# Attention context brought to the output product by transfers instead of turns on TensorE

## Chip, cores, metric

One core of a Trainium2 chip. The time is that of one execution on the device, in microseconds (us): the median of three runs of the kernel before is 952.7.

## The reference

Four batches of 512 tokens, 256 wide. Each goes through a gated block of local attention-free mixing with an MLP, and then a gated block of two mixed multi-head attentions and two of eight experts. The change is in the second block's attention:

```python
q = jnp.einsum('btd,mdhk->mbhtk', n1, mha_wq) + mha_bq[:, None, :, None, :]
kk = jnp.einsum('btd,mdhk->mbhtk', n1, mha_wk) + mha_bk[:, None, :, None, :]
v = jnp.einsum('btd,mdhk->mbhtk', n1, mha_wv) + mha_bv[:, None, :, None, :]
scores = jnp.einsum('mbhtk,mbhsk->mbhts', q, kk) / jnp.sqrt(jnp.float32(KD))
attn = jax.nn.softmax(scores, axis=-1)
ctx = jnp.einsum('mbhts,mbhsk->mbthk', attn, v)
mha_out = jnp.einsum('mbthk,mhkd->mbtd', ctx, mha_wo) + mha_bo[:, None, None, :]
x = x + jnp.einsum('mbtd,bm->btd', mha_out, mha_probs)
n2 = _ln(x, ln2_g, ln2_b)
ffn_probs = jax.nn.softmax(jnp.mean(n2, axis=1) @ ffn_rw + ffn_rb, axis=-1)
```

There are M = 2 attentions of 16 heads, each head 16 wide (KD); all is float32.

## The kernel before

Each engine runs a program of its own, in the order in which it is written, and they meet at semaphores. `batch_row(b, before, after)` holds one batch; parts of the batch before (its experts) and after (its norm, keys, queries, values) are woven into it.

The 32 heads are done in HT = 8 rounds of four (one of each 128-row tile j of the 512 context rows). SyncE stacks the high and low parts of q and k of a round into one of four slots (L433 to L443). TensorE multiplies them once for the maxima (L1300, reduced by VectorE at L980), whose result ScalarE sends back into the slot (L709), and once for the scores (L1316), on which ScalarE takes the exponential (L733). The loop counts steps s, eight a round; the maxima run 12 steps ahead. Products with the values (L1340) gather in bank 6 the 16 context rows and one row of denominators of each of the four heads, 32 rows apart. ScalarE copies that bank to one half of C (L722), TensorE turns it into bank 7, tokens on the rows (L1397), VectorE inverts the denominators (L1033) and multiplies (L1036) into CN. After the last round TensorE turns CN back (L1405), VectorE adds the bias of the values and multiplies by the mix of the two attentions (L1042) into `ctxT`, and TensorE makes the output product (L1416) in 16 matmuls, each two passes in the trace. VectorE adds it to the residual and takes moments (L1048, L800 to L810), GpSimd the root (L535), VectorE the norm (L821, `z_made`), TensorE turns it (L1154), ScalarE applies the affine (L665), and the routing product of the experts follows.

The coming batch's norm is made on VectorE at steps 53 to 56 (L843), its keys and queries are projected at steps 61 to 71 (L1106 from `project_k` and `project_q`), its values after the output product (`project_v`) and its exponentials turned (L1184). `spin` is TensorE work with no use of its result (L1113).

SyncE issues nearly all transfers from one queue in program order; GpSimd and ScalarE have a few.

## Time and profile before

| | |
|---|---|
| median of 3 runs | 952.7 us (951.81 to 952.94) |
| profiled execution | 952.64 us |
| its span | 950.9 us |
| granted TensorE clock, mean | 0.998 |
| TensorE, VectorE, ScalarE, GpSimd busy | 909.1, 630.2, 415.3, 104.6 us |

The span reaches from the first to the last instruction. PE is TensorE, PEld its weight loads, DVE VectorE, ACT ScalarE, POOL GpSimd, SP SyncE; a q behind a name is its queue of transfers. The granted clock is a share of 2.4 GHz. The chain of work is followed back from the last instruction, at each step to what released it, or to the instruction before it on its engine. A matmul in the timeline overlaps the next; in the chain the pieces follow each other, and are taken for durations here.

### The profile page before, as it was taken

The numbers are of one execution on the slowest core, as the hardware profiler recorded it, in microseconds if no ns is written. First come the engines' busy times: TensorE is split into PE (matmuls) and PEld (weight loads), VectorE is DVE, ScalarE is ACT, GpSimd is POOL, SyncE is SP. The second block draws the span as 40 slices with busy tenths as digits, with TensorE's granted clock in tenths as the row PEclk, the third lists the DMA queues.
The fourth block names the chain that finished last, engine by engine and source line by source line (L and its number), as shares of the span: only waits on it lengthen the run. The fifth ranks groups of instructions, "written<-read, shape, count | busy, mean of one in ns | idle before, by whom it ended". The sixth has DMA issues, their size and how long they took to land.

```text
span 950.9 us, 11506 instructions
## 1 busy us (share of the span) xinstructions
PE 909.1 (96%) x4129; PEld 538.5 (57%) x4129; DVE 630.2 (66%) x1277; ACT 415.3 (44%) x789; POOL 104.6 (11%) x108
## 2 busy tenths in 40 slices
PE   8988899999999999999999999999999999999988
PEld 4757445546767545554876645544675754554445
DVE  6766888864735598883762588886473559887221
ACT  3022277772311257776221227777231135767421
POOL 5321000000321000000420100000032100000000
PEclk9999999999999999999999999999999999999999
DMA  8101698502200479712020269750220048870020
GB/s 270 50 1 26 101 108 104 90 2 89 89 0 1 92 101 122 89 46 90 25 66 0 51 95 114 101 90 2 89 90 1 1 95 103 116 91 1 1 88 23
DMA packets 45460, 64.49 MB, mean 68 GB/s; under 512 B 9910, under 2 KB 33884, under 8 KB 45148
## 3 DMA queue, kind: packets, MB, share of 16 engines
q1 hardware_dynamic: 43800, 63.22, 37.6%
q10 hardware_dynamic: 1412, 0.53, 0.2%
q8 instruction: 33, 0.54, 0.2%
q14 instruction: 23, 0.19, 0.1%
...
## 4 chain that ended last, share of the span: by engine, by line
PE 80%; DVE 10%; ACT 4%; SPq 2%; DMA 2%; issue 1%; POOL 0%; DVEq 0%
PE PS L1106 33%; PE PS L1340 13%; PE PS L1300 12%; PE PS L1316 12%; DVE neg_max L980 5%; PE PS L1416 3%; SPq L443 2%; PE PS L1397 2%; PE PS L1193 1%; PE PS L1196 1%; PE PS L1194 1%; PE PS L1154 1%; DMA KS<-k_parts 1%; ACT PROB L733 1%; ACT n2T L665 1%
## 5 line engine op out<-in xcount | busy, mean ns | idle before, releaser
L980 DVE TENSOR_REDUCE neg_max<-PS 128x1 f32<-128x512 f32 x512 | 321.6, 681 | 41.7 <-PE PS L1300 38.6
L733 ACT ACTIVATE PROB<-PS 128x512 f32<-128x512 f32 x512 | 270.2, 602 | 107.4 <-PE PS L1316 106.5
L1300 PE MATMUL PS<-KS,QS 96*128 96x512 f32 x384 | 171.8, 470 | 7.6 <-DMA KS<-k_parts 3.4
L1316 PE MATMUL PS<-QS,KS 98*128 98x512 f32 x384 | 148.2, 403 | 0.8 <-ACT PROB L733 0.8
L1340 PE MATMUL PS<-PROB,V 128*17 128x512 f32 x1024 | 133.8, 598 | 0.0
L1300 PEld LDWEIGHTS PS<-KS,QS 96*128 96x128 f32 x384 | 70.4, 188 | 102.4 <-DVE neg_max L980 77.3
L535 POOL TENSOR_TENSOR rstd<-var_eps,minus_half 128x2 f32<-128x2 f32 (+1 forms) x40 | 32.0, 800 | 654.0 <-DVE var_eps L810 654.0
L1316 PEld LDWEIGHTS PS<-QS,KS 98*128 98x128 f32 x384 | 72.1, 190 | 22.4 <-ACT PROB L733 12.6
L628 ACT ACTIVATE geluT<-PS 128x512 f32<-128x512 f32 x32 | 19.1, 598 | 104.9 <-PE PS L1106 104.9
L1106 PE MATMUL PS<-actT,W 128*128 128x512 f32 x128 | 56.0, 595 | 1.1 <-ACT actT L665 1.1
L1106 PE MATMUL PS<-W,hT 128*128 128x256 f32 x256 | 56.0, 379 | 0.9 <-DVE hT L923 0.9
L1300 PE MATMUL PS<-KS_lent,QS_lent 96*128 96x512 f32 x128 | 54.0, 432 | 0.0
L1106 PEld LDWEIGHTS PS<-W,hT 128*128 128x128 f32 x256 | 48.6, 190 | 9.6 <-issue 3.2
L1316 PE MATMUL PS<-QS_lent,KS_lent 98*128 98x512 f32 x128 | 49.9, 436 | 2.4 <-ACT PROB L733 2.4
L665 ACT ACTIVATE actT<-PS,COLS 128x256 f32<-128x256 f32 x32 | 16.7, 562 | 77.6 <-PE PS L1154 77.6
L883 DVE SCALAR_TENSOR_TENSOR X<-PS,out_w,X 128x512 f32<-128x512 f32 x16 | 12.0, 750 | 49.7 <-PE PS L1106 49.7
L1340 PEld LDWEIGHTS PS<-PROB,V 128*17 128x17 f32 x1024 | 17.4, 95 | 45.1 <-issue 27.6
L1106 PEld LDWEIGHTS PS<-actT,W 128*128 128x128 f32 x128 | 24.0, 190 | 30.8 <-issue 28.7
L1300 PEld LDWEIGHTS PS<-KS_lent,QS_lent 96*128 96x128 f32 x128 | 23.5, 189 | 31.5 <-DVE neg_max L980 27.2
L923 DVE TENSOR_SCALAR hT<-PS,COLS 128x512 f32<-128x512 f32 x16 | 12.0, 750 | 37.6 <-PE PS L1106 37.6
L1316 PEld LDWEIGHTS PS<-QS_lent,KS_lent 98*128 98x128 f32 x128 | 22.7, 189 | 24.3 <-ACT PROB L733 16.7
L1289 PE MATMUL PS<-MWV,actT 128*128 128x512 f32 x64 | 32.7, 591 | 0.0
...
## 6 DMA issues: line engine op xcount, KB each, us to landing
...
QS<-q_parts SPq DMA_DIRECT2D x64, 64.0 KB, 2.3
KS<-k_parts SPq DMA_DIRECT2D x64, 64.0 KB, 2.3
...
```

The costliest lines, as they stand in the source:

```text
L443: sp.dma_start(dst.bitcast(F32), src.bitcast(F32)).then_inc(stacked[r % RING][tiles.stop - 1].sem, 16)
L535: nc.gpsimd.tensor_tensor(rstd[:, h, 0:w], var_eps[:, h, 0:w], minus_half[:, 0:w], ALU.pow).then_inc(done.sem, 1)
L628: act.activation(geluT[:, i, :], PS[:, 6 + i % 2, :], ACT.Gelu).then_inc(gelu_made.sem, 1)
L665: a = act.activation(dst[:, i, h * HW:(h + 1) * HW], PS[:, bank + h, i * HW:(i + 1) * HW], ACT.Identity, scale=col(scale, i), bias=col(bia ...
L733: act.activation(PROB[:, blk % 2, s % NJ, half, :], PS[:, SCORE_BANK + u % SCORE_BANKS, :], ACT.Exp, scale=KD ** -0.5).then_inc(exped.sem, 1)
L980: nc.vector.tensor_reduce(neg_max[:, g % 2, c:c + 1], PS[:, n % MAX_BANKS, :], AX.X, ALU.max, negate=True).then_inc(max_red.sem, 1)
L1106: a = pe.matmul(dst, lhs(k), rhs(k), start=(k == 0), stop=(k == n - 1))
L1289: a = pe.matmul(PS[:, VALUE_BANKS[t], :], actT[:, k, t * P:(t + 1) * P], MWV[:, k, :, :].rearrange("p m d -> p (m d)"), start=(k == 0), st ...
L1300: pe.matmul(PS[:, n % MAX_BANKS, :], QS[slot][0:ROW_MAX, j, t * P:(t + 1) * P], KS[slot][0:ROW_MAX, j, :], start=True, stop=True).then_inc ...
L1316: pe.matmul(PS[:, SCORE_BANK + u % SCORE_BANKS, :], KS[slot][0:ROWS, j, st * P:(st + 1) * P], QS[slot][0:ROWS, j, :], start=True, stop=Tru ...
L1340: a = pe.matmul(PS[QUAD * j:QUAD * j + KD + 1, 6, :], V[:, st, HT * j + blk // 2, :], PROB[:, blk % 2, j, half, :], start=(st == 0), stop= ...
L1416: a = pe.matmul(PS[:, t, 0:D], ctxT[:, j, t * P:(t + 1) * P], MWO[:, j, :], start=(j == 0), stop=(j == NJ - 1))
```

## The change

The turns of C and CN on TensorE, and VectorE's work on them, go. For each round SyncE now moves the 16 context rows of each head from C straight into `ctxT` (`move_context`: four transfers of 32 KB, and one of the four rows of denominators into DEN, except in round 7). The rows of the heads stand in `ctxT` in another order, one attention on each half of the partitions; MWO is loaded in the same order. So tiles 0 and 1 of `ctxT` hold rounds 0 to 3, tiles 2 and 3 rounds 4 to 7, and a column `mix_col` with the mix weight of its half scales them.

The denominators are inverted in three portions (rounds 0 to 3, 4 to 6, and 7), each then spread to the 16 rows of each head in `den_inv`: tiles 0 and 1 of the first two portions by SyncE, 2 and 3 by GpSimd, of the third by SyncE and ScalarE. (The number in `spread` is that of the head's tile j.) VectorE multiplies `ctxT` by them: tiles 0 and 1 at step 64, 2 and 3 after the last round. The output product goes tile by tile, `project_v`'s first tile between; in the last batch there are four spins. The bias of the values is no longer added to the context: its product with MWO is made once, in the first batch, in place of two spins, and added to `mbo_row`. SyncE's load of W1 and W2 for the next batch also waits for the last scale. DEN takes the place of `max_rows` and `sum_wide`, `den_inv` that of X12, `ctxT` that of CN.

The diff, cut to its core:

```diff
+SIDE = P // 2
+ROUNDS_OF_SIDE = HT // 2
+CHUNKS = 2
+PARTS = ((0, 4, 32, 57), (4, 7, 64, 65))
+SCALE_STEP = 64
+MIX_BANK = 6
...
-        CN = at("CN", rn, [P, NT, NJ * P])
-        X12 = sb("X12", [P, NT, D])
+        ctxT = at("ctxT", rn, [P, NJ, T])
+        rx = region(NT * D * 4)
+        X12 = at("X12", rx, [P, NT, D])
+        den_inv = at("den_inv", rx, [P, 2, T])
...
+        def spread(eng, b, part, before, tiles, done=den_spread):
+            eng.wait_ge(den_inverted.sem, den_inverted.at(b, part + 1))
+            if part:
+                eng.wait_ge(ctxT_made.sem, ctxT_made.at(b, 1))
+            elif before is not None:
+                eng.wait_ge(stored.sem, stored.at(before, 2 * 16))
+            first, last, row0, _ = PARTS[part]
+            width, per = T // CHUNKS, NJ * CHUNKS
+            for j in tiles:
+                at0 = SIDE * (j // 2) + KD * (first % ROUNDS_OF_SIDE)
+                for c in range(CHUNKS):
+                    row = row0 + CHUNKS * j + c
+                    src = DEN[row:row + per * (last - first - 1) + 1:per, :]
+                    src = src.rearrange("p (a t) -> p a t", a=1).broadcast_to((last - first, KD, width))
+                    dst = den_inv[at0:at0 + KD * (last - first), j % 2, c * width:(c + 1) * width]
+                    eng.dma_start(dst, src).then_inc(done[j % 2].sem, 16)
+        def spread_last(eng, b, tiles):
+            eng.wait_ge(den_inverted.sem, den_inverted.at(b, len(PARTS) + 1))
+            for j in tiles:
+                at0 = SIDE * (j // 2) + KD * (ROUNDS_OF_SIDE - 1)
+                src = C[QUAD * j + KD:QUAD * j + KD + 1, 0, :].rearrange("p (a t) -> p a t", a=1).broadcast_to((1, KD, T))
+                eng.dma_start(den_inv[at0:at0 + KD, j % 2, :], src).then_inc(den_spread[j % 2].sem, 16)
...
-            def stack_rounds(b, after):
+            def move_context(b, r):
+                sp.wait_ge(c_copied.sem, c_copied.at(b, r + 1))
+                side, n, q = r // ROUNDS_OF_SIDE, r % ROUNDS_OF_SIDE, r % 2
+                for first, last, row, _ in PARTS:
+                    if first <= r < last:
+                        row0 = row + NJ * CHUNKS * (r - first)
+                        sp.dma_start(DEN[row0:row0 + NJ * CHUNKS, :], C[KD:KD + QUAD * (NJ - 1) + 1:QUAD, q, :]).then_inc(den_moved[q].sem, 16)
+                for j in range(NJ):
+                    at0 = SIDE * (j // 2) + KD * n
+                    sp.dma_start(ctxT[at0:at0 + KD, 2 * side + j % 2, :], C[QUAD * j:QUAD * j + KD, q, :]).then_inc(c_moved[q].sem, 16)
+            def stack_rounds(b, before, after):
...
+                    if r >= 5:
+                        move_context(b, r - 5)
...
+                for r in range(HT - 5, HT):
+                    move_context(b, r)
+                    if r == 5:
+                        spread(sp, b, 0, before, (0, 1))
+                    if r == 6:
+                        spread(sp, b, 1, before, (0, 1))
+                spread_last(sp, b, (0, 1))
+                if after is not None:
+                    sp.wait_ge(ctxT_made.sem, ctxT_made.at(b, 3))
...
+                for part in range(len(PARTS)):
+                    spread(pool, b, part, before, (2, 3), pool_spread)
...
-                            act.wait_ge(c_turned.sem, c_turned.at(b, r - 2))
+                            act.wait_ge(c_moved[(r - 1) % 2].sem, c_moved[(r - 1) % 2].at(b, 4 * 16 * ((r - 3) // 2 + 1)))
+                            act.wait_ge(den_moved[(r - 1) % 2].sem, den_moved[(r - 1) % 2].at(b, 16 * ((r - 3) // 2 + 1)))
...
+                spread_last(act, b, (2, 3))
+                if after is not None:
...
+                def invert(part):
+                    first, last, row0, _ = PARTS[part]
+                    for q in range(2):
+                        dve.wait_ge(den_moved[q].sem, den_moved[q].at(b, 16 * len(range(q, last, 2))))
+                    rows = DEN[row0:row0 + NJ * CHUNKS * (last - first), :]
+                    nc.vector.reciprocal(rows, rows).then_inc(den_inverted.sem, 1)
...
-                    r = s // PER_ROUND - 2
-                    if s % PER_ROUND == 0 and 0 <= r < HT:
-                        ct = PS[:, 7, :].rearrange("p (t j c) -> p t j c", t=NT, c=QUAD)
-                        dve.wait_ge(c_turned.sem, c_turned.at(b, r + 1))
-                        linked(nc.vector.reciprocal(denom[:, :, :], ct[:, :, :, KD]))
-                        cn = CN[:, :, :].rearrange("p t (j c) -> p t j c", c=P)[:, :, :, KD * r:KD * r + KD]
-                        dn = denom[:, :, :].rearrange("p t (j a) -> p t j a", a=1).broadcast_to([P, NT, NJ, KD])
-                        nc.vector.tensor_tensor(cn, ct[:, :, :, 0:KD], dn, ALU.mult).then_inc(cn_made.sem, 1)
-                for j in range(NJ):
-                    dve.wait_ge(cn_turned.sem, cn_turned.at(b, j + 1))
-                    g = j // (NJ // M)
-                    nc.vector.tensor_scalar(ctxT[:, j, :], PS[:, 4 + j, :], col("mbv", j),
-                                            mprob[:, g:g + 1], ALU.add, ALU.mult).then_inc(ctxT_made.sem, 1)
+                    if s == PARTS[0][3]:
+                        for m in range(M):
+                            nc.vector.tensor_copy(mix_col[SIDE * m:SIDE * m + SIDE, :], mprob[SIDE * m:SIDE * m + SIDE, m:m + 1])
+                        invert(0)
+                    if s == PARTS[1][3]:
+                        invert(1)
+                    if s == SCALE_STEP:
+                        for q in range(2):
+                            dve.wait_ge(den_spread[q].sem, den_spread[q].at(b, CHUNKS * 16))
+                            dve.wait_ge(pool_spread[q].sem, pool_spread[q].at(b, CHUNKS * 16))
+                        nc.vector.scalar_tensor_tensor(ctxT[:, 0:2, :], ctxT[:, 0:2, :], mix_col[:, 0:1], den_inv[:, :, :],
+                                                       ALU.mult, ALU.mult).then_inc(ctxT_made.sem, 1)
+                dve.wait_ge(c_moved[0].sem, c_moved[0].at(b, 4 * 16 * HT // 2))
+                dve.wait_ge(den_moved[0].sem, den_moved[0].at(b, 16 * HT // 2))
+                dve.wait_ge(c_copied.sem, c_copied.at(b, HT))
+                nc.vector.reciprocal(C[:, 0, :], C[:, 1, :]).then_inc(den_inverted.sem, 1)
+                dve.wait_ge(c_moved[1].sem, c_moved[1].at(b, 4 * 16 * HT // 2))
+                for q in range(2):
+                    dve.wait_ge(den_spread[q].sem, den_spread[q].at(b, 16 * (2 * CHUNKS + 2)))
+                    dve.wait_ge(pool_spread[q].sem, pool_spread[q].at(b, 2 * 16 * CHUNKS))
+                    nc.vector.scalar_tensor_tensor(ctxT[:, 2 + q, :], ctxT[:, 2 + q, :], mix_col[:, 0:1], den_inv[:, q, :],
+                                                   ALU.mult, ALU.mult).then_inc(ctxT_made.sem, 1)
...
-                    spin(SPIN_BANK, SPINS["ff"])
+                    pe.wait_ge(mha_loaded, 16 * (8 + 2 * sum(len(shifted(j)) for j in range(NJ))))
+                    pe.wait_ge(vectors_copied, 2)
+                    for m in range(M):
+                        side = slice(SIDE * m, SIDE * m + SIDE)
+                        for k in range(NJ):
+                            a = pe.matmul(PS[:, MIX_BANK + m, 0:D], COLS[side, COL["mbv"] + k:COL["mbv"] + k + 1].broadcast_to((SIDE, P)),
+                                          MWO[side, k, :], start=(k == 0), stop=(k == NJ - 1))
+                    a.then_inc(bias_mixed, 1)
-                    pe.wait_ge(mha_loaded, 16 * (5 + 2 * sum(len(shifted(j)) for j in range(NJ))))
+                    pe.wait_ge(bias_added, 1)
...
-                    if g >= 4:
-                        pe.wait_ge(cn_made.sem, cn_made.at(b, g - 3))
+                    else:
+                        pe.wait_ge(max_copied.sem, max_copied.at(b, g - 1))
...
-                    if s % PER_ROUND == PER_ROUND - 2 and r >= 1:
-                        pe.wait_ge(c_copied.sem, c_copied.at(b, r))
-                        if r + 1 <= HT:
-                            pe.wait_ge(max_copied.sem, max_copied.at(b, min(r + 2, HT)))
-                        if r >= 2:
-                            pe.wait_ge(cn_made.sem, cn_made.at(b, r - 1))
-                        for t in range(NT):
-                            a = pe.transpose(PS[:, 7, t * P:(t + 1) * P], C[:, (r - 1) % 2, t * P:(t + 1) * P], ident[:, :])
-                        a.then_inc(c_turned.sem, 1)
-                pe.wait_ge(cn_made.sem, cn_made.at(b, HT))
-                for j in range(NJ):
-                    for t in range(NT):
-                        a = pe.transpose(PS[:, 4 + j, t * P:(t + 1) * P], CN[:, t, j * P:(j + 1) * P], ident[:, :])
-                    a.then_inc(cn_turned.sem, 1)
-                    pe.wait_ge(q_exp_made.sem, q_exp_made.at(after, ND))
-                for h in range(2):
-                    for j in range(NJ):
-                        if h == 0:
-                            pe.wait_ge(ctxT_made.sem, ctxT_made.at(b, j + 1))
-                        for t in range(*HALVES[h]):
-                            a = pe.matmul(PS[:, t, 0:D], ctxT[:, j, t * P:(t + 1) * P], MWO[:, j, :],
-                                          start=(j == 0), stop=(j == NJ - 1))
-                    a.then_inc(mo_done.sem, 1)
+                for k in range(NJ):
+                    if k == 2 and after is not None:
+                        project_v(after, range(1))
+                    if k == 2 and after is None:
+                        spin(LAST_SPIN_BANK, SPINS["side"])
+                    if k != 1:
+                        pe.wait_ge(ctxT_made.sem, ctxT_made.at(b, max(k, 1)))
+                    for t in range(NT):
+                        if after is not None and k == 0 and t == 2:
+                            pe.wait_ge(q_exp_made.sem, q_exp_made.at(after, ND))
+                        a = pe.matmul(PS[:, t, 0:D], ctxT[:, k, t * P:(t + 1) * P], MWO[:, k, :],
+                                      start=(k == 0), stop=(k == NJ - 1))
+                        if k == NJ - 1 and t % 2:
+                            a.then_inc(mo_done.sem, 1)
-                    project_v(after)
+                    project_v(after, range(1, NT))
```

TensorE at the end of the first batch, before:

```order
L1316 MATMUL PS<-QS_lent,KS_lent 128x512 x2
L1340 MATMUL PS<-PROB,V 17x512 x12
L1106 MATMUL PS<-embT,WQ 128x512 x2
L1397 MATMUL PS<-ident,C 128x128 x4
L1106 MATMUL PS<-embT,WQ 128x512 x2
L1405 MATMUL PS<-ident,CN 128x128 x16
L1416 MATMUL PS<-MWO,ctxT 128x256 x16
L1106 MATMUL PS<-WV,embT 128x256 x8
L1184 MATMUL PS<-ident,ekT 128x128 x8
```

And now:

```order
L1416 MATMUL PS<-QS_lent,KS_lent 128x512 x2
L1440 MATMUL PS<-PROB,V 17x512 x12
L1199 MATMUL PS<-embT,WQ 128x512 x4
L1501 MATMUL PS<-MWO,ctxT 128x256 x8
L1199 MATMUL PS<-WV,embT 128x256 x2
L1501 MATMUL PS<-MWO,ctxT 128x256 x8
L1199 MATMUL PS<-WV,embT 128x256 x6
L1277 MATMUL PS<-ident,ekT 128x128 x8
```

Twenty turns are gone, and the product is in two halves with a value tile between.

SyncE's queue at the same place, from round 5's move on, now (before, the loads of W follow the load of x directly):

```order
L476 DMA DEN<-C 8x1x256 [waits c_copied]
L479 DMA ctxT<-C 16x512 x4
L409 DMA den_inv<-DEN 64x1x256 [waits den_inverted]
L409 DMA den_inv<-DEN 64x1x256 x3
L476 DMA DEN<-C 8x1x256 [waits c_copied]
L479 DMA ctxT<-C 16x512 x4
L409 DMA den_inv<-DEN 48x1x256 [waits ctxT_made,den_inverted]
L409 DMA den_inv<-DEN 48x1x256 x3
L479 DMA ctxT<-C 16x512 [waits c_copied]
L479 DMA ctxT<-C 16x512 x3
L417 DMA den_inv<-C 16x1x512 [waits den_inverted]
L417 DMA den_inv<-C 16x1x512
```

Ten issues stand behind the second inversion, the last two also behind the third.

VectorE there, before:

```order
L851 TENSOR_TENSOR k_shift<-COLS,k_max 128x1 [waits front_link]
L1033 RECIPROCAL denom<-PS 128x16 [waits c_turned]
L1036 TENSOR_TENSOR CN<-PS,denom 128x16x16 [waits dve_link]
L1042 TENSOR_SCALAR ctxT<-PS,COLS,mprob 128x512 [waits cn_turned] x4
L1048 TENSOR_TENSOR res<-PS,res 128x512 [waits mo_done,res2_made]
```

And now:

```order
L925 TENSOR_TENSOR k_shift<-COLS,k_max 128x1 [waits front_link]
L1124 SCALAR_TENSOR_TENSOR ctxT<-ctxT,mix_col,den_inv 128x1024 [waits den_spread1,pool_spread1,pool_spread0,den_spread0]
L1067 RECIPROCAL DEN<-DEN 24x256 [waits den_moved1,den_moved0]
L1130 RECIPROCAL C<-C 128x512 [waits c_copied,den_moved0,c_moved0]
L1135 SCALAR_TENSOR_TENSOR ctxT<-ctxT,mix_col,den_inv 128x512 [waits pool_spread0,den_spread0,c_moved1]
L1135 SCALAR_TENSOR_TENSOR ctxT<-ctxT,mix_col,den_inv 128x512 [waits pool_spread1,den_spread1]
```

The first scale stands in front of the second inversion, and both in front of the third.

## Rows read from the trace of the kernel before

**Rows 1.** The page, busy us of each engine, share of the span and instructions

```profile
PE 909.1 (96%) x4129; PEld 538.5 (57%) x4129; DVE 630.2 (66%) x1277; ACT 415.3 (44%) x789; POOL 104.6 (11%) x108
```

**Rows 2.** The page, chain that ended last, by engine

```profile
PE 80%; DVE 10%; ACT 4%; SPq 2%; DMA 2%; issue 1%; POOL 0%; DVEq 0%
```

**Rows 3.** The chain in a round of the second batch: start us, us, what

```profile
366.47 0.44 PE PS L1397 x4
366.91 0.23 PE PS L1300
...
379.26 0.44 PE PS L1397 x4
```

**Rows 4.** Windows: us, busy (count) PE, PEld, DVE, ACT, POOL; granted clock, DMA, GB/s

```profile
351.00:426.00 75.00, 75.00 (x406) 38.59 (x405) 65.27 (x123) 52.61 (x100) 0.00 (x0) 1.00 0.64 88
```

**Rows 5.** The chain at the end of the second batch

```profile
444.57 2.85 PE PS L1340 x24
...
451.49 1.75 PE PS L1405 x16
453.24 6.91 PE PS L1416 x32
460.15 3.45 PE PS L1106 x16
```

**Rows 6.** Timeline of the same end: start us, us, engine, line, operation

```profile
445.12 0.16 DVE L851 TENSOR_TENSOR k_shift<-COLS,k_max 128x1 f32<-128x1 f32 x1
...
447.49 0.60 ACT L722 ACTIVATE C<-PS 128x512 f32<-128x512 f32 x1 [2.03 <-PE PS L1340]
...
460.18 0.69 DVE L1048 TENSOR_TENSOR res<-PS,res 128x512 f32<-128x512 f32 x1 [1.30 <-PE PS L1416]
...
462.17 0.73 DVE L821 TENSOR_SCALAR nat<-res,mean_var,rstd 128x256 f32<-128x256 f32 x2
...
463.16 0.74 DVE L821 TENSOR_SCALAR nat<-res,mean_var,rstd 128x256 f32<-128x256 f32 x2 [0.27 <-POOL rstd L535]
```

**Rows 7.** Groups of instructions: line engine op, names, shapes, count | busy us, mean ns

```profile
L899 DVE RECIPROCAL y_den<-y_den 128x512 f32<-128x512 f32 x8 | 26.8, 3353 | 0.3
...
L883 DVE SCALAR_TENSOR_TENSOR X<-PS,out_w,X 128x512 f32<-128x512 f32 x16 | 12.0, 750 | 49.7 <-PE PS L1106 49.7
```

**Rows 8.** Lines of the transfers: ns min/median/max; SPq, issues KB each and us to landing; POOL

```profile
L443 SPq DMA_DIRECT2D QS<-q_parts x128: 567/594/2593, 93.4 to 837.1; - x128
...
L427 SPq DMA_DIRECT2D KS_lent<-ones x4: 782/790/862, 79.6 to 765.9; - x4
...
KS<-k_parts SPq DMA_DIRECT2D x64, 64.0 KB, 2.3
...
L394 POOL DMA_DIRECT2D vec_rows<-in_L_ffn_ln_b x2: 521/521/521, 3.6 to 4.1; - x2
...
L394 POOL DMA_DIRECT2D vec_rows<-in_L_xattn_b x1: 521/521/521, 3.1 to 3.1; - x1
...
DMA to landing us min/median/max: 4.8/5.2/6.4
```

**Rows 9.** DMA in 40 slices: 425 to 435 us (`QS_lent<-max_rows`), then 79 to 86 (`KS_lent<-ones`)

```profile
GB/s 0 0 0 0 0 0 0 0 0 0 0 0 0 0 0 0 31 35 0 66 0 0 0 33 0 0 0 0 0 0 0 0 0 0 0 0 0 0 0 0
...
q10 hardware_dynamic: 34, 0.02, 0.6%
...
GB/s 0 0 0 0 0 0 0 0 0 0 0 15 23 20 20 483 281 0 0 562 187 0 0 562 187 0 140 468 140 0 0 0 0 0 0 0 0 0 0 0
```

**Rows 10.** The chain at the end of the last batch

```profile
894.53 0.61 ACT C L722
...
905.56 0.70 DVE res L1048
```

**Rows 11.** Timeline of the first batch, where its product of the hidden layer has ended

```profile
79.30 1.88 PE L1113 MATMUL PS<-ones 128*128 128x512 f32 x4
...
82.27 0.66 PE L1154 MATMUL PS<-ident,nat 128*128 128x128 f32 x4 [1.09 <-DVE nat L821]
```

57 lines of the change are left out of this document (37 added, 20 removed).

## The prediction

> **What bounds the kernel now.** First the busy shares: TensorE works 96% of the span [rows 1], and the chain that ended last is 80% TensorE [rows 2]. So a matmul taken from a stretch in which TensorE never waits is worth its time, and one from a stretch that waits for another engine is worth less. Second, one round of the attention loop, in order of time: the pieces of the chain touch each other and all are TensorE's, the four turns of C (L1397, 0.44 us) between the scores; the next four come 12.8 us later, one round [rows 3]. The window over nearly six rounds says the same: TensorE busy 75.00 of 75.00 us at granted clock 1.00 (its 2.4 GHz level), VectorE 65.27, ScalarE 52.61 [rows 4]. VectorE has 13% to spare there, and the change takes work from it. Third, the end of a batch, where the context becomes the output product. I call the end of the last L1340 of a batch T0 (444.57 + 2.85 = 447.42 in the second batch). After it come the query projection (from 447.42), the turns of CN (451.49, 1.75 us) and 32 passes of the output product (453.24 to 460.15, 6.91 us, 0.216 each) [rows 5]: the product ends at T0 + 12.73. TensorE never waits there either. In the last batch T0 is 894.53 and the product ends when L1048 can begin, at 905.56: T0 + 11.03 [rows 10].
>
> **Loop.** Removed are 32 turns a batch, eight groups of 0.44 us. Five groups stand in the rounds with maxima, where the chain is all TensorE: 5 x 0.44 = 2.20 us a batch. The sixth (near 429 and 880 us) stands where ScalarE's exponentials set the pace; I count 0, at most 0.44. The seventh stands between two key projections of the coming batch: 0.44 in the first three batches, 0 in the last, which has no projection and is paced by ScalarE. The eighth is past T0. Sum: 2.64 us in each of three batches, 2.20 in the last. VectorE loses reciprocal and multiply of each round and has more room. SyncE gains five transfers a round (one of denominators, four of context), behind the stacking of round r + 5. At 0.60 us each [rows 8] that is 3 us of issuing in rounds that last 12.8 us and have eight stacking transfers. The next stacking waits for scores and is wanted a round later, so these hide. If this cover were gone each round would lose up to 3 us. ScalarE now copies C only when the copy two rounds older has been moved; a move issued a round and more ahead is long down by then (2.3 us), and behind ScalarE's copy would stand its exponentials and TensorE's next value products.
>
> **End of a batch, first three.** TensorE after T0 does both query projections (3.6 us; the turns between them are gone), two tiles of the product (16 x 0.216 = 3.45) and one value tile (0.86): at T0 + 7.9 it wants `ctxT_made` 2. Without that wait the product would end at T0 + 7.9 + 3.45 = T0 + 11.4, 1.3 us sooner than before. What it then waits for is new:
> VectorE: k_shift ends at T0 - 2.1, then the scale of two tiles (128x1024, 1.3 us, twice the 0.75 of L883, less overhead), then the second reciprocal. L899 shows 3.35 us for 128x512, so 256 columns take 1.7 [rows 7]: done at about T0 + 0.9. The third is 128x512, wants C's last copy (T0 + 0.7 [rows 6]) and ends at T0 + 4.3.
> SyncE from T0 + 0.9: four spreads, four moves of round 7, two last spreads, in one queue: ten issues. An SBUF to SBUF issue takes 0.59 at the median of L443 and 0.79 for L427, which also repeats its source; gaps are 0.04 [rows 8]. Ten take 6.3 to 8.3 us. A 64 KB transfer lands 2.3 us after its issue began [rows 8]. The ninth (tile 0's) so lands at T0 + 8.2 to 9.8 and the tenth 0.6 to 0.8 later; then VectorE scales two tiles, 0.8 each. GpSimd's four run beside: 0.52 each to issue and 4.8 to 6.4 to land, in the busy first microseconds [rows 8]: T0 + 7.3 to 8.9. ScalarE's two follow the third reciprocal and are sooner.
> So `ctxT_made` 2 comes at T0 + 9.0 to 10.6, and the last 16 passes (3.45) end at 12.5 to 14.1. I take 13.5, a little above the middle, since GpSimd's four may land last. That is 0.8 us later than before, with TensorE idle for about 2 us.
> Behind the product: its halves now end 0.86 us apart instead of 3.45, so VectorE does the first half's add and moments (2.0 us, as 460.18 to 462.17) before the second's, whose norm ends 3.72 us after its add begins [rows 6]. The norm ends at product + 5.1 instead of 3.7. In the first three batches this was covered by three value tiles, turns of EK and ScalarE's copies; now it takes their place and the routing comes about 0.2 us sooner relative to the product.
> Each of three batches: -2.64 + 0.8 - 0.2 = -2.0 us; three: -6.1.
>
> **Last batch.** There the second part's spreads are issued before T0. The third reciprocal ends at T0 + 4.1, SyncE's last two are issued by T0 + 5.4 and land by T0 + 7.1; the first scale is done at T0 + 7.2. TensorE is busy with tiles 0 and 1 (3.45) and four spins (3.44) until 6.9: product end T0 + 10.7, 0.3 sooner. But no cover hides the norm: +1.3. With the loop: -2.2 - 0.3 + 1.3 = -1.2 us.
>
> **Setup.** In place of two spins (four passes of 0.43) TensorE does 16 passes for the bias (3.46 us from 79.1, end 82.5), where before it took up the turns at 82.27 [rows 11]: +0.25. The extra loads of MWO and mbv lie under the first batch; 0. The load of W1 and W2 for the next batch, now issued behind the last scale (T0 + 11 instead of T0 - 2.8), is wanted 40 us later; 0.
>
> Sum on the profiled execution of 952.64 us (span 950.9 and 1.7 around it): -6.1 - 1.2 + 0.25 = -7.1, so 945.5. The profiled run lies 0.1 below the median of 952.7, so I leave it.
>
> **A rule weighed.** A transfer of two rows (16 KB, `QS_lent<-max_rows`) shows 34 packets: 32 pieces of 512 B and two more, which I read as one ending for each of two DMA engines. It moves at about 33 GB/s over 0.5 us; `KS_lent<-ones`, also two rows, at about 20 over some 0.75 us [rows 9]: 16 and 10 GB/s for an engine. The spreads read four rows (part one) or three (part two) and may use as many engines.
> The Trainium skill, "DMA: Bandwidth & Descriptors", section on why a DMA increments its semaphore by 16, states that rule: the engines used are the largest number up to 16 that divides the slowest dimension of both sides, and on SyncE's path the lowest-numbered ones. By that rule, the spreads run on four and three engines, the same ones each time; the trace agrees on two rows.
>
> **Rivals.**
> (a) Everything new is hidden, and the sixth group counts: product at T0 + 11.4, so each of three gains 2.64 + 0.44 + 1.3 + 0.2 = 4.6; sum -13.7 - 1.2 + 0.25, 938.0; half of the surplus gives about 941. For: VectorE and the queues are nearly idle there. Against: ten issues in one queue are longer than the cover.
> (b) Few engines: one 1 KB row to 16 partitions is 16 KB for one engine, 1.0 us at 16 GB/s and 1.6 at 10. At 1.0 this is nearly hidden behind the issues (the forecast, plus some tenths); at 1.6 SyncE's four follow each other in 6.4 us, land at T0 + 9.3, the moves and last spreads at 10.6; the product ends at T0 + 14.9. Per batch -2.64 + 2.2 - 0.2 = -0.6; last about -0.9; sum 950.0. By the rule of the Trainium skill above, this is the case that would come.
> (c) The same, and GpSimd's spreads fall on the same three engines: 8 to 12.8 us. At 1.6 us each the last lands at T0 + 17 and the product ends at T0 + 21.3, +5.8 a batch, last +5.9: 976; at 1.0 us each the product ends at about T0 + 16.5, +0.9 a batch and last: 956. It decides from the point where the spreads need more than about 8 us in sum. Against: two queues can hold different engines.
> (d) GpSimd's issue grows with rows. L394 shows 0.52 us for two rows and for eight; none of 64. If 64 rows took 4 us, four take 16 us twice a batch, in front of VectorE's first scale: near 1000. The flat row speaks against it.
> (e) The loop gives nothing back, because stacking transfers or VectorE at a round's edge hold it: 945.5 + 10.1 = 955.6. Against: VectorE's 65 of 75 us.
>
> **How the numbers follow.** Forecast (942 to 949) 0.47; (a) 0.12; (b) 0.16, half of it under 950.8; (c) 0.10; (d) 0.08; (e) 0.07. A measurement can tell about 0.2% (1.9 us) from no change. Faster than 950.8: 0.47 + 0.12 + 0.08 = 0.67; within: 0.08; slower than 954.6: 0.10 + 0.08 + 0.07 = 0.25. The range leaves out (d), the larger part of (c) and a tail of (a): 940 to 957.
>
> **What the profile after would show.** Right: no L1397 and L1405; rounds of 12.3 instead of 12.8 us, still all TensorE; TensorE idle some 2 us ahead of the third tile of the product, released by VectorE, which waits for a transfer issued by SyncE; granted clock 1.00. Wrong: that wait above 4 us or VectorE's first scale waiting for GpSimd's spreads (c, d); a wait of TensorE or ScalarE in a round (e); idle so long that the granted clock falls to its lower level, which no row shows before.

## The result, and the profile after

| | before | after |
|---|---|---|
| median | 952.8 us (4 runs, 951.81 to 954.63) | 964.5 us (4 runs, 961.35 to 967.72) |
| profiled execution, its span | 952.64, 950.9 us | 967.72, 966.0 us |
| mean granted clock | 0.998 | 0.989 |

The ratio is 1.0121 (95% interval 1.0095 to 1.0147). The forecast was 945.5 with a range up to 957: the change makes the kernel slower, by 11.7 us, where I expected 7 us less. The page of the kernel after, beside [rows 1, 2]: busy times, the granted clock in 40 slices, the chain by engine, and two groups of instructions with the idle time before them.

```profile
span 966.0 us, 11379 instructions
PE 905.4 (94%) x3957; PEld 524.0 (54%) x3957; DVE 641.6 (66%) x1230; ACT 413.3 (43%) x789; POOL 124.8 (13%) x140
PEclk9999999999999999999899999999999999999999
PE 65%; DVE 15%; DMA 6%; issue 4%; SPq 4%; ACT 4%; POOL 3%; DVEq 0%; POOLq 0%
L1416 PE MATMUL PS<-QS,KS 98*128 98x512 f32 x384 | 148.6, 403 | 3.4 <-DMA QS<-max_rows 1.7
L1501 PE MATMUL PS<-MWO,ctxT 128*128 128x256 f32 x128 | 35.5, 437 | 12.0 <-DVE ctxT L1135 12.0
```

TensorE's share of the chain fell from 80% to 65%, and transfers and VectorE took its place. The output product (now L1501) has 12.0 us of idle time ahead of it, and a pass takes 437 ns on average against 379 before: it waits, and then it is slow. One slice shows a clock of 8. The timeline of the end of the second batch, which answers to [rows 5, 6] (T0 is 448.89 here):

```profile
448.07 1.74 DVE L1067 RECIPROCAL DEN<-DEN 24x256 f32<-24x256 f32 x1
449.85 3.42 SPq L409 DMA_DIRECT2D den_inv<-DEN  x4
449.85 3.35 DVE L1130 RECIPROCAL C<-C 128x512 f32<-128x512 f32 x1
450.11 2.38 POOL L409 DMA_DIRECT2D den_inv<-DEN  x4 [11.02 <-DVE DEN L1067]
453.23 2.09 ACTq L417 DMA_DIRECT2D den_inv<-C  x2
453.31 3.27 SPq L479 DMA_DIRECT2D ctxT<-C  x4
455.99 1.03 PE L1199 MATMUL PS<-WV,embT 128*128 128x256 f32 x4
456.63 1.59 SPq L417 DMA_DIRECT2D den_inv<-C  x2
460.59 1.42 DVE L1135 SCALAR_TENSOR_TENSOR ctxT<-ctxT,mix_col,den_inv 128x512 f32<-128x512 f32 x2 [7.38 <-DMA den_inv<-C]
461.39 6.16 PE L1501 MATMUL PS<-MWO,ctxT 128*128 128x256 f32 x16 [4.38 <-DVE ctxT L1135]
466.79 0.69 DVE L1141 TENSOR_TENSOR res<-PS,res 128x512 f32<-128x512 f32 x1 [4.79 <-PE PS L1501]
```

The steps are those of the forecast as far as SyncE's ten issues, which end at T0 + 9.3. The ninth is issued at 456.63, and its transfer is what VectorE waits for until 460.59, nearly 4 us. TensorE idles 4.38 us, and its last 16 passes take 6.16 us, which at 0.216 each would be 3.5. The windows over the same end tell why (us, then busy time and count of PE, then of PEld, DVE, ACT, POOL; granted clock, DMA share, GB/s):

```profile
456.00:458.00 2.00, 1.02 (x5) 0.56 (x3) 0.00 (x0) 0.00 (x0) 0.00 (x0) 1.00 0.48 69
458.00:460.00 2.00, 0.00 (x0) 0.00 (x0) 0.00 (x0) 0.00 (x0) 0.00 (x0) 0.88 0.69 31
460.00:462.00 2.00, 0.61 (x2) 0.52 (x3) 1.41 (x2) 0.00 (x0) 0.00 (x0) 0.50 0.05 6
462.00:464.00 2.00, 2.00 (x6) 1.62 (x5) 0.00 (x1) 0.00 (x0) 0.00 (x0) 0.50 0.10 33
464.00:466.00 2.00, 2.00 (x6) 1.53 (x6) 0.00 (x0) 0.00 (x0) 0.00 (x0) 0.50 1.01 418
466.00:468.00 2.00, 2.00 (x10) 1.72 (x9) 1.17 (x3) 0.00 (x0) 0.00 (x0) 0.91 1.02 365
```

Two things are to be seen. From 458 to 460 the 16 DMA engines are 69% busy and move 31 GB/s: busy, and nearly nothing gets through. And the granted clock falls to 0.50, the 1.2 GHz level, in that idle stretch and stays there until after 466.

I cut both traces at the same marks: the first row maximum of a batch, T0, the end of the output product, and the first pass of the experts' routing. The trace is that of the slowest of the four executions, so its difference is 15.1 us where that of the medians is 11.7. Each entry of the table is after less before, summed over the four batches, beside what the prediction had in its sum.

| stretch | predicted | measured | by batch |
|---|---|---|---|
| start to the first maximum (setup) | +0.25 | +1.4 | 98.27 to 99.64 |
| rounds, first maximum to T0 | -10.1 | -5.9 | -1.85, -1.04, -1.08, -1.92 |
| T0 to the end of the product | +2.1 | +14.6 | +3.20, +5.93, +4.12, +1.39 |
| product to routing | +0.7 | +4.9 | +0.94, +0.93, +0.95, +2.07 |
| the rest | 0 | +0.1 | |
| sum | -7.1 | +15.1 | |

The end of the product is 12.5 of the 22 us between forecast and profile, the rounds 4.2, the norm behind the product 4.2, the setup 1.1.

### The profile page after: what moved, and what is told of

It is laid out like the page before. It is cut to its first block, busy times and chain, and to the rows that moved or that the text cites. A ratio compares the mean times of both kernels' runs of the same rounds, so it can differ in the third digit from the quotient of the medians.

```text
span 966.0 us, 11379 instructions
## 1 busy us (share of the span) xinstructions
PE 905.4 (94%) x3957; PEld 524.0 (54%) x3957; DVE 641.6 (66%) x1230; ACT 413.3 (43%) x789; POOL 124.8 (13%) x140
## 4 chain that ended last, share of the span: by engine, by line
PE 65%; DVE 15%; DMA 6%; issue 4%; SPq 4%; ACT 4%; POOL 3%; DVEq 0%; POOLq 0%
PE PS L1199 29%; PE PS L1440 11%; PE PS L1416 10%; PE PS L1400 10%; DVE neg_max L1058 5%; SPq L500 2%; ACT PROB L805 2%; DMA QS<-max_rows 2%; PE PS L1501 2%; DMA den_inv<-C 1%; DVE y_den L972 1%; DMA KS<-k_parts 1%; PE PS L1247 1%; DVE y_den L973 1%; DMA QS_lent<-max_rows 1%
## 5 line engine op out<-in xcount | busy, mean ns | idle before, releaser
L1501 PE MATMUL PS<-MWO,ctxT 128*128 128x256 f32 x128 | 35.5, 437 | 12.0 <-DVE ctxT L1135 12.0
L1501 PEld LDWEIGHTS PS<-MWO,ctxT 128*128 128x128 f32 x128 | 27.5, 221 | 21.7 <-DVE ctxT L1135 14.0
```

Source lines behind the costliest of these rows:

```text
L1501: a = pe.matmul(PS[:, t, 0:D], ctxT[:, k, t * P:(t + 1) * P], MWO[:, k, :], start=(k == 0), stop=(k == NJ - 1))
```

## The experiments

Each ran beside the kernel before on the same chip, whose median in those groups was 952.6 to 952.8. T0 and the stretches are as above; "scale" is the start of VectorE's scale of tile 2 in us after T0, and the last column is summed over the batches.

| run | median us | scale, by batch | product, after less before |
|---|---|---|---|
| kernel after | 964.5 | 9.7, 11.7, 10.9, 7.9 | +14.6 |
| e1_spins | 961.6 | 11.2, 11.9, 11.0, 7.9 | +10.9 |
| e2_v_cover | 960.3 | 11.0, 11.6, 10.9, 7.9 | +10.3 |
| e3_no_third | 949.9 | 8.2, 8.2, 8.2, 4.5 | -0.5 |
| e4_one_turn | 948.5 | | -1.3 |
| e5_pool_last | 961.3 | 9.8, 10.1, 9.7, 7.9 | +11.4 |
| e6_halves | 958.0 | 9.8, 11.7, 10.8, 7.9 | +13.0 |
| e7_both_nospin | 953.3 | 9.6, 10.1, 9.7, 7.9 | +9.5 |
| e8_both_spins | 952.2 | 9.4, 10.1, 9.8, 7.9 | +6.1 |
| e9_src16 | 953.3 | 8.9, 9.3, 8.9, 6.4 | +4.0 |
| e10_pool_moves | 967.8 | 9.9, 10.8, 10.1, 7.9 | +11.0 |
| e11_v3 | 953.3 | 10.4, 10.1, 9.8, 7.9 | +7.1 |
| e12_moves_first | 954.2 | 8.2, 10.0, 9.9, 7.9 | +8.0 |
| e13_shuffle | 954.2 | 8.9, 9.0, 9.1, 7.2 | +3.1 |
| e14_shuf_halves | 948.9 | 8.9, 9.0, 9.4, 7.2 | +3.4 |
| e15_shuf_v2 | 950.9 | 8.8, 9.0, 9.2, 7.2 | +3.1 |
| e16_turns_back | 968.7 | 9.7, 11.7, 10.2, 7.9 | +10.6 |

My first theory was that SyncE's queue of ten issues sets the wait and that the clock adds to it. The rivals: GpSimd's spreads land last; the expected gain of the rounds never existed.

**The clock, and what covers the wait.** Ahead of the wait for tile 2, four spins; and in a second kernel all four value tiles:

```diff
                     if k == 2 and after is not None:
                         project_v(after, range(1))
+                        spin(LAST_SPIN_BANK, 4)
```

> Changed kernel with four idle spins of TensorE (8 passes of 0.43 us, 3.44 us) put behind the one value tile and ahead of the wait for ctxT_made 2, in the first three batches. Theory A (the wait of 2.4 to 4.4 us drops the granted clock to 0.50 and the last 16 passes of the product then take 5.1 to 6.2 us instead of 3.45): granted clock 1.00 through the product, last 16 passes 3.4 to 3.5 us in each batch, 6.3 us back in sum, less about 1 us where the spins are longer than the wait (first batch): 958 to 960, and every mean clock of a run at 0.997 or more except for a drop in the setup. Rival B (the slow passes are a matter of the weight transfers that start at the same time, not of the idle time): passes stay at 0.44 us with the clock low or not, 964 to 966.

961.6 us, ratio 1.0092 (1.0063 to 1.0121). The clock stayed at 1.00 through all four products, and the last 16 passes took 3.72 us instead of 5.1 to 6.2. Three batches gained 3.8 us at the product. That is less than the 6.3 of theory A, and the median, 2.9 us below the kernel after, is a little above its range: in the first batch the scale itself came 1.5 us later than in the kernel after, and the clock then fell at other places, for instance at 470 to 473 us. So the slow passes are the clock's doing and not the weight transfers', which started 0.64 us behind the first of these passes in both runs.

> Changed kernel with all four value tiles of the coming batch ahead of the third context tile instead of one (2.6 us more useful work in the wait). Theory A: clock 1.00 through the product, product end 1.5 to 3 us sooner than in the changed kernel; behind it TensorE has only the turns of EK to do while VectorE normalizes, so an idle stretch of over 4 us moves there. If the clock stays up: 958 to 960. If it falls there, it costs at the turns and the routing instead: 961 to 964. Rival B (value tiles after the product already hid the norm, so taking them from there costs what it gives): 964 to 966.

960.3, ratio 1.0086 (1.0063 to 1.0109): the same size, with the clock at 0.50 from 464 to 471 us, in the stretch behind the product, as feared. The work that hides the wait is taken from the norm's cover: in the third batch the routing came 11.3 us behind the product instead of 10.5.

**The third portion.** Left out are `spread_last` on SyncE and ScalarE and the wait for it; the last round is then not divided by its own denominators.

> Leaves out the spreads of the third portion (the last round's inverted denominators) and the wait for them; the reciprocal and everything else stays. What is still waited for is the second portion's eight spreads and the moves of round 7. Theory A (the SyncE queue of ten issues and the landing of its last two set the wait): the scale of tile 2 starts 1 to 3 us sooner (T0 + 8.8 instead of T0 + 9.7, 11.7 and 10.9), the idle time is 1.5 to 2 us, the clock falls less or not at all: 955 to 959. Rival B (GpSimd's four spreads land last): nothing moves, 963 to 966. Rival C (the moves of round 7 are late by themselves): 961 to 964.

949.9, ratio 0.9966 (0.9953 to 0.998). More than any theory gave: 14.6 us, and the product ended at T0 + 12.7, as before. Rival B falls: GpSimd's four spreads are down before T0 + 8.2. Rival C falls too, as the moves of round 7 alone are no later. But theory A did not say why its two transfers should cost 14 us.

**Where the rounds' gain is.** In the kernel before, three of the four turns of C in a group are left out, so that three quarters of the context are stale, and no moves are added:

```diff
-                        for t in range(NT):
+                        for t in range(NT if b == 0 and r == 1 else 1):
```

> Kernel before, with one of the four turns of C in each group left out of nothing but its work: three of four turns are not done (one tile is turned, the rest of the bank is stale), no moves are added. 0.33 of 0.44 us goes from each group. Theory A (the loop is TensorE's and the moves are what spoils it in the changed kernel): 5 groups x 4 batches x 0.33 + 3 x 0.33 + 1 x 0.33 x 4 for the last group behind T0 = 6.6 + 1.0 + 1.3 = 8.9 us less, 944 to 945; no wait for QS<-max_rows above 0.5 us. Rival B (a shorter round by itself makes the row maxima late: their transfer has 4.8 us to land): waits for QS<-max_rows once or twice a batch, 1 to 2 us a batch given back, 946 to 950.

948.5, ratio 0.9938 (0.9912 to 0.9964). In the second and last batch the rounds were 1.8 and 1.6 us shorter, what 5 to 5.5 groups of 0.33 give, with one wait of 0.8 us for the row maxima in the whole run. In the third batch the clock was at 0.50 from 560 to 563 us, and its rounds took 1.1 us more than before. The time is in rival B's range, but not by the waits that it names. The turns are worth what the chain said, and the clock takes part of it back in this trace, which I had not counted on. Of the five executions the one with the highest mean clock, 0.999, took 943.4 us, about theory A's time.

**Who issues.** The third portion's two spreads of SyncE go to GpSimd; its queue is eight long then, not ten.

```diff
...
-                spread_last(sp, b, (0, 1))
...
+                spread_last(pool, b, (0, 1), pool_spread)
```

> Changed kernel with the third portion's two spreads of SyncE issued by GpSimd instead, which is free by then: SyncE has eight issues at the end of a batch instead of ten, the work is the same. Theory A (SyncE's queue of ten issues sets the wait): GpSimd issues them at T0 + 4.4 to 5.7 and they land 2.7 to 3 us later, SyncE's eighth issue is over at T0 + 6.8 and lands at T0 + 8.8; the scale of tile 2 ends at T0 + 9.7, the product at T0 + 13.3 instead of 15.9 to 18.7, fewer drops of the clock: 952 to 955. Rival B (GpSimd's transfers take 4.8 to 6.4 us to land, as its L394 did before): T0 + 10.5 and later, 958 to 962. Rival C (reading one partition's row for 16 partitions is slow whoever issues it, 3.9 to 4.1 us): 956 to 960.

961.3, ratio 1.0084 (1.0062 to 1.0105), a time of B's range, but not by its mechanism. The timeline of its second batch (T0 at 446.91):

```profile
451.25 1.82 ACTq L417 DMA_DIRECT2D den_inv<-C  x2
451.31 3.89 SPq L479 DMA_DIRECT2D ctxT<-C  x4
451.51 1.02 POOL L417 DMA_DIRECT2D den_inv<-C  x2 [1.00 <-DVE C L1130]
457.01 1.42 DVE L1135 SCALAR_TENSOR_TENSOR ctxT<-ctxT,mix_col,den_inv 128x512 f32<-128x512 f32 x2 [5.79 <-DMA ctxT<-C]
```

All third spreads were issued within 1.9 us of the reciprocal's end (451.22), and GpSimd's landed 4.4 us after their issue. VectorE waited longest for the moves of round 7 beside them. They were slow now: their four issues took 3.89 us where the run without the third portion has 2.47, and they landed after 3.0 to 3.8 us against 2.0 to 2.5 there. My theory of the queue falls. In this run the spreads of one row hold up the moves that run with them.

**The product by halves.** The last two tiles are applied to tokens 0 to 255 first:

```diff
-                for k in range(NJ):
+                for k, h in ((0, 0), (0, 1), (1, 0), (1, 1), (2, 0), (3, 0), (2, 1), (3, 1)):
...
-                    for t in range(NT):
+                    for t in range(*HALVES[h]):
...
```

> Changed kernel with the last two context tiles applied half by half (both tiles for tokens 0 to 255, then both for 256 to 511) instead of tile by tile, so that the first half of the product ends 0.86 us and more ahead. The wait and the clock are as in the changed kernel. Theory A (the routing comes 0.94 us later behind the product in the first three batches and 2.0 in the last because both halves end together): each comes back, 0.9 x 3 + 0.9 = 3.6 us, 959 to 962. Rival B (the wait for VectorE behind X and the routing sets it, or the tail is TensorE's): 963 to 966.

958.0, ratio 1.0051 (1.0031 to 1.007), 6.5 us less, more than the 3.6 worked out: the routing came 8.3 to 8.6 us behind the product instead of 10.5 in the first three batches. (The 1.7 us at the product belong to the clock, which stayed up there in the third batch of this trace.) The timeline of the kernel after shows what the arithmetic left out, and behind it the same place in the kernel before:

```profile
471.75 1.63 DVE L895 TENSOR_SCALAR nat<-res,mean_var,rstd 128x256 f32<-128x256 f32 x2 [0.27 <-POOL rstd L604]
471.77 2.18 POOL L618 TENSOR_TENSOR EK_far<-EK 128x256 f32<-128x256 f32 x3
473.30 1.74 DVE L1149 SCALAR_TENSOR_TENSOR X<-res,gates,xs 128x1024 f32<-128x1024 f32 x1
```

```profile
463.81 1.28 DVE L1056 SCALAR_TENSOR_TENSOR X<-res,gates,xs 128x1024 f32<-128x1024 f32 x1
465.25 2.11 POOL L549 TENSOR_TENSOR EK_far<-EK 128x256 f32<-128x256 f32 x3 [2.12 <-ACT EK L655]
```

With both halves ending together, the norm of the second half and X fall on GpSimd's EK_far and take 1.63 and 1.74 us; in the kernel before they took 0.74 [rows 6] and 1.28, and EK_far began after both. By halves the norm is done before GpSimd starts, and both take 0.74 and 1.28 again. The Trainium skill, "SBUF — State Buffer", section on who interferes with whom, says that VectorE and GpSimd hold one pair of ports in turns; these rows agree.

> Both of the above: GpSimd issues two of the third portion's spreads, and the product's last tiles go half by half. If the two add up: 948 to 952 by theory A of each; 955 to 960 if the spreads' landing is the limit.

953.3, ratio 1.0007 (0.9992 to 1.0022): 11.2 us together, a little more than 3.2 and 6.5, and between the two ranges: slower than 948 to 952, as the scale still starts at T0 + 9.6 to 10.1.

> The same with one spin (0.86 us) ahead of the wait for the third tile, one behind the turns of EK and one between the two halves of turns of the normalized rows. Theory A (idle stretches of TensorE of 1 to 2 us at the end of a batch let the granted clock fall, 3.4 us at 0.50 each time, about 1.7 us lost each): no clock below 0.95 from T0 to the routing of any batch, 1.5 to 5 us less than the same kernel without spins: 945 to 949. Rival B (the clock falls anyway or the spins delay what is behind them): within 1 us of it or slower.

952.2, ratio 0.9998 (0.9988 to 1.0009). The clock stayed at 1.00 from T0 to the routing in every batch, and the product gained 3.4 us. The two spins behind it cost most of that again: the routing came 9.6 us later instead of 8.3 to 8.6. About 1 us in all, which is rival B's case, and the two intervals overlap.

**What is slow in the third portion.** The same spreads read C's first 16 rows of a group instead of its one row of denominators 16 times; the last round is divided by the wrong numbers:

```diff
-                src = C[QUAD * j + KD:QUAD * j + KD + 1, 0, :].rearrange("p (a t) -> p a t", a=1).broadcast_to((1, KD, T))
+                src = C[QUAD * j:QUAD * j + KD, 0, :]
```

> Changed kernel in which the four spreads of the third portion read 16 different partitions (C's first 16 rows of each group) instead of one partition 16 times: same bytes, destination, queues and waits; the last round's values are divided by the wrong numbers. Theory A (packets that all read one partition's row are slow, 0.3 us for 1 KB against 0.1 of the others, and they hold up the moves beside them): den_inv<-C lands 2.3 to 2.9 us after its issue instead of 3.7 to 4.1; the last batch's scale starts at T0 + 6.6 to 7.1 instead of T0 + 7.9, the other batches' at T0 + 8.8 to 9.6 instead of 9.7, 11.7 and 10.9; 956 to 961. Rival B (only the length of SyncE's queue and the bytes count): T0 + 7.9 in the last batch, 963 to 966.

953.3, ratio 1.001 (0.9997 to 1.0024): 11.2 us less, by the choice of source rows alone. Issues, bytes, destination and waits are the same. From SyncE's first issue to the scale it now took 2.0 to 2.3 us in every batch. In the last batch the scale started at T0 + 6.4. Theory A holds, and was too small.

The same remedy for a kernel that leaves nothing out: VectorE copies the denominator to all 32 lanes of its group (a lane shuffle), then inverts, and the spreads read 16 rows as in the run before:

```diff
-                nc.vector.reciprocal(C[:, 0, :], C[:, 1, :]).then_inc(den_inverted.sem, 1)
+                linked(nc.vector.stream_shuffle(C[:, 0, :], C[:, 1, :], [KD] * 32))
+                nc.vector.reciprocal(C[:, 0, :], C[:, 0, :]).then_inc(den_inverted.sem, 1)
...
```

> Changed kernel, computing the reference, in which VectorE first copies each denominator of the last round to all 32 lanes of its group (one lane shuffle, 128x512) and then inverts, so that the third portion's four spreads are plain transfers from 16 different partitions. Theory A (packets from one partition's row are slow and held up what ran beside them, which the run with 16 wrong source rows put at 11 us): that run's 953.3 plus 0.6 to 1 us a batch for the shuffle: 954 to 957. Rival B (that run gained from something its wrong numbers changed): 961 to 965.

954.2, ratio 1.0012 (1.0 to 1.0024), in theory A's range: the wrong numbers of the run before it had nothing to do with it. The shuffle takes 0.73 us. The transfers at the end of the last batch, in two stretches of equal length, the first of the kernel after (909.9 to 914.1 us), the second of this one (898.35 to 902.55); DMA is the busy share in tenths over 40 slices of 0.105 us, where a packet's whole time counts in the slice in which it starts:

```profile
DMA  1000000000055649965999965890704341321000
DMA packets 137, 0.14 MB, mean 32 GB/s; under 512 B 71, under 2 KB 71, under 8 KB 137
q1 hardware_dynamic: 73, 0.07, 34.7%
q10 hardware_dynamic: 64, 0.07, 10.2%
```

```profile
DMA  0000000000035195137294210000000000000000
DMA packets 128, 0.13 MB, mean 31 GB/s; under 512 B 64, under 2 KB 64, under 8 KB 128
q10 hardware_dynamic: 64, 0.07, 7.8%
q1 hardware_dynamic: 64, 0.07, 7.2%
```

The same four transfers of 32 KB, all but alone on the engines (nine packets of the first stretch are others'). From one row each they are on the way for 26 slices, 2.7 us; from 16 rows each for 13 slices, 1.4 us. The packets' time is 44.9% of 16 x 4.2 us, 30.2, against 15.0%, 10.1 us. The 128 packets of the second stretch are 64 rows of 2 KB and 64 small ones, sixteen for each transfer; read as in the prediction, one ending for each engine, that is all 16 engines. A packet takes nearly three times as long when it is read from the one row.

One row to many partitions is not slow by itself. The second portion's spreads of SyncE also read each row 16 times, three rows a transfer. Its queue from 903.9 to 907.5 us of the kernel after, where they run beside GpSimd's:

```profile
q1 hardware_dynamic: 204, 0.20, 16.0%
```

That is 9.2 us of packet time: 192 packets of 1 KB, at most 48 ns each, and twelve small ones, three for each transfer, so by the same reading three engines. What is slow here is a row that sixteen engines read at once. Packet size and number of rows differ as well between the two portions, and no run changed the number of engines alone.

The Trainium skill, "SBUF — State Buffer", section on the DMA port swizzle, has a rule that I did not weigh: four neighbouring partitions, and the four that are 32 further, share one of 16 ports, which gives 27.6 GB/s. By its formula the rows 16, 48, 80 and 112 of C lie on two ports, so 128 KB would take 2.4 us, an estimate from the page's figure, and the 64 rows of the second kernel lie on eight. The first stretch agrees with that, at 2.7 us. In the second, eight ports would allow 0.6 us by the same estimate and it took 1.4, so something else holds it. No run here moved the rows to other partitions to separate ports from rows.

**By halves, with the shuffle.**

> The same with the last two context tiles applied half by half, worth 6.5 us in the changed kernel. If the two add: 949 to 951; faster than before by more than 0.2% below 950.8. If the norm's chain is then held by something else: 951 to 954.

948.9 us, ratio 0.9959 (0.9943 to 0.9974): the two add, as expected, and it is faster than both kernels, with nothing left out. This is the version to keep. It is still 3.4 us slower than the forecast for the kernel after. In its profiled execution (947.25 us, the fastest but one of its runs) the clock was 1.00 throughout.

> The same with two value tiles ahead of the wait instead of one (0.86 us more work in an idle time of about 1.7 us). Theory A (the idle time is what lets the clock fall at the product): no drop between the last value product and the product's end, 1 to 2 us less than without: 947.5 to 950. Rival B (the drop moves behind the product): equal, 949 to 951.

950.9, ratio 0.9981 (0.997 to 0.9992), 2 us slower. The product ended no sooner, and the routing came 9.7 instead of 8.3 us behind it: a value tile taken from behind the product is missing there. Theory A's gain did not come, and the time is in rival B's range. In both profiled executions the clock was 1.00 to the end, e14's idle stretches of 1.7 us at the product included, and they are 1.3 us apart. Whether the rest is a drop that moved, as rival B says, stays open: five of this kernel's twelve executions have a mean clock under 0.995 and none of e14's eight, but none of the five has a trace.

**Two more on the end of the batch.** Both stand on the kernel of e7, with three value tiles ahead of the wait; in the second SyncE also issues the moves of round 7 ahead of the second portion's spreads (first three batches).

> The kernel with GpSimd's two last spreads and the product by halves (953.3), with three value tiles ahead of the wait for the third context tile instead of one: 1.7 us more useful work of TensorE in the wait, no spins. Theory A (the clock falls after the idle stretch): no drop before the product, which ends at T0 + 13.7 to 14.5 in the first three batches; 950 to 952. Rival B (the idle time and with it the drop only moves behind the product): 953 to 955.

953.3, ratio 1.0003 (0.9991 to 1.0016), the time of rival B: the clock did stay up at the product, as theory A had it, and the product improved by 2.4 us, but the routing lost 1.1 to 1.5 a batch.

> The same, and in the first three batches SyncE issues the four moves of round 7 ahead of its four spreads of the second portion, so that they have landed when the third portion's spreads begin. Theory A (the third portion's one-row spreads slow the moves that run beside them, 3.4 us to land instead of 2.1): tile 2's scale starts at T0 + 8.7 to 9.2 instead of 9.6 to 10.1, product end T0 + 12.9 to 13.4, 948.5 to 951. Rival B (whatever runs beside them lands late): within 0.7 us of the kernel without this change.

954.2, ratio 1.0016 (1.0002 to 1.0029), 0.9 us slower than without, just outside rival B's 0.7 and far from theory A. In one batch the scale started at T0 + 8.2, in the two others at 9.9 and 10.0, and in the second batch VectorE now waited for the second portion's spreads (5.71 us). With the third portion's one-row spreads on the way, this order of issue only changed what is late.

**The rounds again.** The moves of rounds 0 to 6 issued by GpSimd:

> Changed kernel with the moves of rounds 0 to 6 (denominators and context) issued by GpSimd instead of SyncE; round 7 stays SyncE's. Theory A (moves in SyncE's own queue push the stacking transfers and the row maxima's transfers aside): waits for QS<-max_rows fall from 5.8 us of weight loads in 9 cases to under 1.5 us, the loops take 119.0 to 119.6 us from the first maximum to T0, 961 to 963. Rival B (the transfers share the 16 DMA engines whoever issues them): the waits stay at 3 to 6 us, 963 to 966; or GpSimd's longer landing (2.7 us and more) holds ScalarE's copies or the first portion's reciprocal, over 966.

967.8, ratio 1.0147 (1.0115 to 1.018). The waits for the row maxima grew to 11.9 us of weight loads in 13 cases. The rounds of the first batch took 6 us more than in the kernel after; about 3.4 of them are the clock, at 0.50 from 99 to 102 and from 147 to 150 us. The time is in the last part of rival B's range, but ScalarE's copies show no wait for a move. Issuing the moves from GpSimd relieves nothing.

Four turns of the identity put back where seven of the eight groups of turns had been, the moves kept:

> Changed kernel with four turns of the identity put back, without use, where seven of the eight groups of turns of C stood: TensorE's rounds have their old length and the moves of SyncE stay. Theory A (the moves make the row maxima's transfers late, whatever the length of a round): TensorE still waits for QS<-max_rows, 3 to 6 us of weight loads in 5 cases or more, and the loops take 122.5 to 124 us: 971 to 976. Rival B (the shorter round alone makes them late, 0.44 us sooner wanted): the waits are gone (under 0.5 us in one case, as before) and the loops take 121.5 to 122: 969 to 972.

968.7, ratio 1.0164 (1.014 to 1.0187), a little under both ranges. Who waits for the transfers of the row maxima, in the kernel before, in the kernel after, then here:

```profile
who waited for it (us, times):
  PEld PS L1316: 0.3, 1
```

```profile
who waited for it (us, times):
  PEld PS L1416: 5.8, 9
  PE PS L1416: 2.0, 5
```

```profile
who waited for it (us, times):
  PEld PS L1416: 0.3, 1
```

With the old length of a round the waits are as in the kernel before, moves or not, as rival B said; the rounds of the second and third batch took 121.86 and 121.53 us, the old time. Those of the first and last took 1.7 and 0.8 us more than in the kernel before, the first with the clock at 0.50 from 99 to 102 us. So a shorter round is needed for the waits. That the moves have a part in them is likely, but not shown: without moves there was only one wait (e4), but there a group lost 0.33 us and not 0.44, and no run has the full shortening without moves. In the nine cases of the kernel after the loads began 4.5 to 5.6 us after the issue of the row maxima, and this now falls on the moment when a round opens.

## Why the prediction was wrong

**What bounds the kernel** was right, and the turns of C are worth their 0.44 us: in the kernel before, leaving three of four out shortened the rounds by 1.6 to 1.8 us a batch where the clock did not fall.

**Loop, -10.1 us.** Measured -5.9. Of the fourteen traces with this loop unchanged the rounds gained between 4.7 and 8.8 us, 6.6 in the middle. The step that failed is "so these hide": I asked whether the moves delay the next stacking, and not who else waits for a transfer. The row maxima, issued by ScalarE, came 0.28 us too late once in the kernel before, and too late 9 times after, 5.8 us of weight loads in all. The window over the rounds of the second batch, before and after, with columns as above:

```profile
325.88:447.42 121.54, 118.47 (x589) 58.78 (x587) 97.51 (x198) 77.89 (x146) 3.86 (x3) 1.00 0.56 80
328.40:448.89 120.49, 116.17 (x561) 55.70 (x559) 97.33 (x189) 77.30 (x146) 6.38 (x7) 1.00 0.60 89
```

TensorE has 2.3 us less to do and the stretch is 1.05 shorter: the rest has become idle time. Over the four batches it is 9.4 us less work and 3.5 us more idle time. The clock has no part in it in this trace, 1.00 in the rounds of every batch; it has in others, where it fell within a round (e3, e4, e10). In the run with spins (e1), whose weight loads waited 2.2 us for row maxima instead of 5.8, the rounds gained 8.8.

**End of a batch, +0.8 us each.** This is the step that turned the sign. The counting of issues was right: SyncE's tenth issue ended at T0 + 9.3 (forecast 7.2 to 9.2), and the second and third reciprocals ended where forecast (T0 + 0.9 and 4.3). The failed term is the landing: 2.3 us for a 64 KB transfer, taken from [rows 8], where 16 rows are read, for a transfer that reads one row 16 times. From the ninth issue to the scale it took 3.7 us in the last batch, where nothing else was on the way, and 2.9 to 4.1 in the others, and it slowed the moves beside it. With the shuffle, which changes the source and adds 0.73 us ahead of the inversion, the product ends at T0 + 13.4, 13.6 and 13.6: the forecast's 13.5. So this term would have held with the price of a 16-row source; the whole sum would not, as that kernel takes 954.2 us. I had doubted the one-row source, but in the wrong portions and by the wrong price. Rivals (b) and (c) gave the first two portions' spreads four and three engines, and the trace shows three endings for each of the second portion's; but 16 KB took an engine at most 0.8 us and not 1.0 to 1.6 (16 packets of 48 ns), and with these spreads alone (e3) the product ended no later than before. The third portion, where sixteen engines read one row, I gave the price of an ordinary transfer.

**The clock** was named as a sign of being wrong and had no price. It fell at the product in three batches and made 16 passes 1.4 to 2.4 us longer each time than the 3.72 us of e1, 5.5 us of the 14.6.

**Norm, +0.7 us.** Measured +4.9. The step that failed is that the norm, ending at product + 5.1, takes the place of the value tiles and costs nothing there: it left out that GpSimd's EK_far now runs beside it and stretches the second half's norm from 0.74 to 1.63 us. The product by halves, which undoes this, took 7.8 us off this stretch in its trace and 6.5 off the median.

**Last batch, product at T0 + 10.7.** Measured 12.4; 11.0 with 16 source rows (e9) and 11.7 with the shuffle. Here nothing else is on the way, and the price of the one row is seen alone: 1.5 us.

**Setup, +0.25 us.** The first maximum came 1.4 us later, though the mix of the bias is not the reason. Both kernels do the same work from 44 to 66 us; the windows, of before and of after:

```profile
50.00:52.00 2.00, 1.52 (x4) 0.81 (x5) 0.79 (x1) 0.42 (x1) 1.92 (x2) 1.00 0.04 8
```

```profile
50.00:52.00 2.00, 1.72 (x2) 0.84 (x3) 0.59 (x1) 0.22 (x1) 1.92 (x2) 0.50 0.04 8
```

The clock was at 0.50 for some 3.5 us after an idle time of 1.11 us that both have. In the eleven traces with the mix in place where it did not fall there, the first maximum came at 97.97 to 98.27 us, no later than before.

**Rivals.** The median lies in the range of (c), by another mechanism: not shared engines but slow packets. That its range was hit is luck. (b), the case of the rule weighed, falls with the 48 ns above. (d) is refuted: GpSimd's four issues took 2.4 us. (e), a loop that gives nothing, is refuted; it gave 5.9 of 10.1 us. All three signs of being wrong appeared: a wait above 4 us, a wait in a round, a lower clock. The range was too narrow since each of these was a rival or a remark by itself, and none of my cases had them together, though one long wait brings the clock and the norm with it.
